# A four-stage transformer kernel on one Trainium2 core: other places in the written order, and two head groups to one bank of sums

## The chip, the core and the metric

One core of a Trainium2 chip (trn2) runs the kernel. Its engines work side by side and each takes its instructions in the order in which the program gives them: PE (TensorE, matrix products), DVE (VectorE), ACT (ScalarE), POOL (GpSimd) and SP (SyncE, which here only issues transfers). They wait for each other through semaphores. The metric is device time in microseconds (us), median of several runs.

## The reference

Input x has 8 batches of 512 rows and 128 columns. Four stages each add the layer norm of their result to x:

```
x = x + LN(attention(LN(x)))     16 heads of 8 columns, bias -|i-j| * 0.5^h
x = x + LN(lora_ffn(LN(x)))      base product + 8 routed rank-8 updates
x = x + LN(wkv(LN(x)))           time-decay scan over the 512 rows
x = x + LN(moe(LN(x)))           8 experts, hidden 512, the best 2 of 8 kept
attention: softmax(q k^T / sqrt(8) + bias) v, per head, then an output product
```

All is float32 in and out. The softmax divides by the sum of its exponentials.

## The kernel before, in words

The kernel writes out by hand one order for all engines. `make_plan` (L96) gives each step a place (a number), sorts the steps by place, and `run_plan` (L231) lets each engine run its share of the steps in this one order. A place is no time: it only says which step stands ahead of which in an engine's queue. One unit of place is a slot. A batch has 16 slots (`STEPS`), and batch b starts at place 16 b. A step named at -12 for batch 2 stands at 32 - 12 = 20.

**Attention.** In a slot PE makes four products q k^T for the row maxima (`event`, L846, 128x512, one head and one block of 128 rows each). DVE adds the bias and takes the maximum of each (L1120), in four banks of PSUM in turn for as long as no expert works. Six slots later (`LAG`) PE makes the transposed products, ACT takes the exponential (L709), POOL multiplies the diagonal block by its bias (L617), and `weigh_values` (L904) multiplies by v. The first batch gets its stacked q and k from 16 `build` steps on PE (L880) that ACT copies out; later batches get them through DRAM (`store_parts`, `stack`).

**The sums.** `v_aug` holds for each head its 8 columns of v and a column of ones, so that the product gives the weighted values and, in a ninth row, the sum of the exponentials. The four heads of a group are computed side by side in one bank (`BANK_PV`), at partitions 0, 32, 64 and 96. After the four slots of a group ACT copies the bank to `heads_t` (`head_out`, L712), PE turns it with four transposes (`head_transpose`, L916, rows of L920), and DVE divides (`head_norm`, L1135). So each batch has four copies, 16 transposes and four divisions. The next group's first product waits for the copy.

**The chain.** The other steps of a batch (`CHAIN`, or `SPREAD_CHAIN` for batches 0 and 7, L64 to L73) follow its attention: output product, the three norms between the stages, the LoRA stage, the wkv stage, the gate. A norm is made of statistics on DVE (`stats_*`), powers and products on POOL (`rsqrt_shift`, L571, or `rsqrt_twice`, L577, both at the place of the statistics) and four ACTIVATEs on ACT (`normalize`, L719, at the place `norm_*`), which wait for POOL. Transposes and products of all these steps go through one bank (`misc`), so each waits until the one before it in the plan has been read.

**Preparation.** `PREPARE` (L60) holds load, norm, q, k, the split into three bf16 parts and v of the next batch, at places some 18 to 6 ahead of its start. The experts of batch b begin at place 16 b + 46. From there PE has two hidden blocks per slot besides.

**Constants.** `tables` (place 3.3) makes the matrix `fold` on DVE from the loaded identity and waits for all small loads and for ACT's `td`. Eight `fold` steps (3.6 to 7.1) multiply the experts' first weights by it: PE, then a copy by ACT, in `misc`. `keep_busy` issues products without use ahead of the start.

Of the kernel before, what the change touches and what calls it, by code (L numbers as in the profile page):

```python
# [10 lines left out]
ALU = mybir.AluOpType  # L11
# [3 lines left out]
P = 128  # L15
# [40 lines left out]
LAG = 6  # L56
MOE_AT = 46
ROW_RING = 3

PREPARE = [  # L60
    (-18.0, "load_x"), (-15.5, "stats_a"), (-15.0, "norm_a"), (-14.1, "ht_a"), (-13.4, "q_mm"), (-13.1, "k_mm"),
    (-12.9, "split_rest"), (-12.6, "split_mid"), (-12.5, "split_low"), (-12.2, "store_parts"), (-6.4, "v_mm"),
    (20.0, "load_skip")]
CHAIN = [  # L64
    (23.9, "heads_all"), (24.4, "attn_mm"), (24.9, "res_a"), (25.4, "stats_b"), (25.9, "norm_b"),
    (26.4, "lora_t"), (26.9, "route"), (27.4, "outer"), (27.9, "outer_t"), (28.6, "lora_mm"), (28.9, "stats_bo"),
    (29.4, "res_b"), (29.9, "stats_c"), (30.9, "norm_c"), (31.6, "wkv_t"), (31.65, "delta"),
    (31.9, "mix_k"), (32.1, "wkv_k"), (32.4, "mix_v"), (32.6, "wkv_v"), (32.9, "mix_r"), (33.1, "wkv_r"),
    (33.15, "wkv_num"), (33.6, "wkv_gate"), (34.1, "wkv_mul"), (34.4, "wkv_out"), (34.9, "stats_co"),
    (35.4, "res_c"), (35.9, "stats_d"), (36.4, "norm_d"), (36.9, "moe_t"), (37.4, "gate"),  # L70
    (37.9, "share"), (38.4, "share_t")]

SPREAD_CHAIN = [  # L73
    (23.9, "heads_all"), (24.9, "attn_mm"), (25.5, "res_a"), (26.0, "stats_b"), (26.6, "norm_b"), (27.4, "lora_t"),
    (28.4, "route"), (28.9, "outer"), (29.9, "outer_t"), (30.9, "lora_mm"), (31.3, "stats_bo"), (31.9, "res_b"),
    (32.4, "stats_c"), (33.4, "norm_c"), (33.9, "wkv_t"), (33.95, "delta"), (34.6, "mix_k"), (34.9, "wkv_k"),
    (35.2, "mix_v"), (35.9, "wkv_v"), (36.3, "mix_r"), (36.6, "wkv_num"), (36.9, "wkv_r"), (37.5, "wkv_gate"),
    (38.3, "wkv_mul"), (38.9, "wkv_out"), (39.4, "stats_co"), (40.0, "res_c"), (40.5, "stats_d"), (41.2, "norm_d"),
    (41.9, "moe_t"), (42.9, "gate"), (43.4, "share"), (43.9, "share_t")]
# [3 lines left out]
STACKS_AT, STACKS_EVERY, STACKS_EVERY_FIRST = -9.9, 0.4, 0.7  # L83
BUILDS = 2 * PAIRS
# [11 lines left out]
def make_plan():  # L96
# [146 lines left out]
def layer_norms_attention_lora_wkv_moe_kernel(nc, t):  # L243
    ctx = ExitStack()
    with ctx:
# [164 lines left out]
        def _(sp):  # L410
# [48 lines left out]
            def load_skip(b):  # L459
                if b > 0:  # L460
                    sp.wait_ge(S["res_a"], at(b, 0, 1))
                fetch(x_skip, b, "x_skip_loaded")

# [71 lines left out]
        def _(pool):  # L535
            def constants(_):
# [102 lines left out]
        def _(act):  # L639
# [153 lines left out]
        def _(pe):  # L793
# [216 lines left out]
        def _(dve):  # L1010
# [123 lines left out]

            def head_norm(b, g):  # L1135
                cols = tiles(misc).rearrange("p t (h c) -> p t h c", c=32)
                dve.wait_ge(S["misc_ready"], use("head_t", b, g) + 1)
                dve.reciprocal(inv_sum[:], cols[:, :, :, DH]).then_inc(S["inv_s"], 1)
                dve.wait_ge(S["inv_s"], at(b, g + 1, GROUPS))
                dve.tensor_tensor(heads[:, :, HG * g:HG * g + HG, :], cols[:, :, :, 0:DH],  # L1140
                                  inv_sum[:].unsqueeze(3).to_broadcast([P, NT, HG, DH]), ALU.mult
                                  ).then_inc(S["misc_free"], 1)

# [196 lines left out]
```

## Time and profile before

| | |
|---|---|
| median of 3 runs | 1082.83 us (1082.77 to 1083.33) |
| the profiled execution: its time | 1086.06 us |
| its span, first to last instruction | 1084.3 us |
| mean granted clock of PE, share of full | 0.954 |
| busy: PE, DVE, ACT, POOL | 987, 624, 595, 478 us |

Busy time is counted over the whole span, so it averages over stages with different limits; the views by stretch show these. A row of an engine's timeline gives start, duration, line, operation, tiles, count, and in brackets how long the engine was idle ahead of it and what ended that. "Idle before" in a grouped row is the sum of such times. The granted clock is 1.0 at 2.4 GHz and 0.5 at 1.2 GHz.

### The profile page before, as it was taken

To read this page: it belongs to the slowest core of one execution; us is meant where nothing else is said; L and a number is where in the kernel's file an instruction comes from. 1 tells how busy PE (TensorE), PEld (TensorE's weight loads), DVE (VectorE), ACT (ScalarE), POOL (GpSimd) and SP (SyncE) were. 2 spreads that over 40 slices of the span, in tenths; PEclk is the share of its full clock that TensorE was granted. 3 is DMA by queue.
4 is the path that set the end of the run, shared out by engine and by line. 5 is a ranking of instruction groups with operands and counts; after the bars stand their busy time and mean duration, and the time that the engine had idled before them with its cause. 6 is when DMAs were issued, how large, how long until landed. Compare 5 with 4: busy or idle time off the path is not lost.

```text
span 1084.3 us, 13925 instructions
## 1 busy us (share of the span) xinstructions
PE 986.8 (91%) x4176; PEld 363.1 (33%) x4176; DVE 623.7 (58%) x2076; ACT 594.9 (55%) x1148; POOL 477.7 (44%) x871
## 2 busy tenths in 40 slices
PE   6887877668899999999999999999999999989997
PEld 2221222123233332333333433333233333444443
DVE  2568565794685657666776568566766562234100
ACT  4547655544566655765575556656465555444332
POOL 5225544642554454644564356445444544232110
PEclk8979887885999999999999999999999999999999
DMA  2312310010112110221112101201100111110110
GB/s 58 114 38 70 104 49 15 26 43 19 49 31 76 32 49 31 55 65 49 30 50 54 50 26 39 70 31 40 40 21 2 39 40 31 30 39 11 41 48 10
DMA packets 42306, 46.46 MB, mean 43 GB/s; under 512 B 7804, under 2 KB 31599, under 8 KB 40879
## 3 DMA queue, kind: packets, MB, share of 16 engines
q1 hardware_dynamic: 42230, 45.57, 15.4%
q8 instruction: 33, 0.54, 0.2%
q14 instruction: 43, 0.34, 0.1%
HBM read 37.40 MB, written 7.73 MB: 42 GB/s over the span
## 4 chain that ended last, share of the span: by engine, by line
PE 69%; DVE 16%; issue 4%; ACT 3%; SPq 3%; POOL 3%; DMA 2%; POOLq 0%; DVEq 0%; ACTq 0%
PE ps L795 64%; DVE biased L1120 5%; PE ps L806 2%; SPq L440 1%; DVE mixed L1197 1%; PE ps L920 1%; DVE normed_do L1087 1%; DVE x_res L1087 1%; DMA k_stack<-qk_parts_dram 1%; DVE den L1205 1%; PE ps L902 1%; DVE num L1209 1%; ACT probs L709 1%; DVE stats_do L1077 1%; DVE x_attn L1087 1%
## 5 line engine op out<-in xcount | busy, mean ns | idle before, releaser
L1120 DVE CUSTOM_DVE_ANT_0 biased<-ps,band 128x512 bf16<-128x512 f32 x512 | 329.9, 683 | 212.5 <-PE ps L795 212.2
L617 POOL TENSOR_TENSOR probs<-probs,near 128x128 f32<-128x128 f32 x512 | 244.9, 486 | 356.4 <-ACT probs L709 349.8
L709 ACT ACTIVATE probs<-ps 128x512 f32<-128x512 f32 x512 | 277.4, 596 | 49.0 <-PE ps L795 48.3
L765 ACT ACTIVATE hidden<-ps 128x512 f32<-128x512 f32 x256 | 152.6, 596 | 237.3 <-PE ps L795 237.0
L795 PE MATMUL ps<-hidden,w 128*128 128x512 f32 x512 | 280.0, 629 | 0.0
L795 PE MATMUL ps<-x_share,w 128*128 128x512 f32 x512 | 263.1, 595 | 0.3 <-POOL x_share L628 0.2
L795 PE MATMUL ps<-q_stack,k_stack 62*128 62x512 bf16 x512 | 165.2, 399 | 18.8 <-ACT probs L709 17.3
L795 PE MATMUL ps<-k_stack,q_stack 60*128 60x512 bf16 x512 | 163.8, 401 | 15.7 <-DVE maxima L1120 14.9
L795 PE MATMUL ps<-probs,v_aug 128*9 128x512 f32 x1024 | 143.4, 634 | 3.2 <-POOL probs L617 3.2
L795 PEld LDWEIGHTS ps<-hidden,w 128*128 128x128 f32 x512 | 82.3, 188 | 148.7 <-issue 100.2
L795 PEld LDWEIGHTS ps<-x_share,w 128*128 128x128 f32 x512 | 90.3, 190 | 81.9 <-issue 80.4
L628 POOL TENSOR_TENSOR x_share<-x_row,h_t_d 128x512 f32<-128x512 f32 x64 | 81.7, 1278 | 68.6 <-PE ps L795 54.8
L795 PEld LDWEIGHTS ps<-k_stack,q_stack 60*128 60x128 bf16 x512 | 32.2, 95 | 165.3 <-issue 93.3
L795 PEld LDWEIGHTS ps<-q_stack,k_stack 62*128 62x128 bf16 x512 | 31.4, 95 | 44.3 <-ACT probs L709 35.0
L1077 DVE BATCH_NORM_STATS2 stats_do<-normed_do 128x6 f32<-128x128 f32 x32 | 7.0, 280 | 65.2 <-ACT normed_do L642 65.2
L1120 DVE DVE_READ_ACCUMULATOR2_ANT maxima<- 128x1 f32 x512 | 41.6, 81 | 0.0
L1130 DVE TENSOR_SCALAR max_parts<-ps 16x128 bf16<-16x128 f32 x32 | 8.7, 273 | 48.8 <-PE ps L902 48.8
L795 PEld LDWEIGHTS ps<-probs,v_aug 128*9 128x9 f32 x1024 | 15.3, 89 | 53.6 <-issue 37.8
L596 POOL TENSOR_TENSOR qk<-qk,qk_parts 128x512 f32<-128x512 f32 x16 | 18.3, 1159 | 23.0 <-ACT qk_parts L680 18.5
L1218 DVE RECIPROCAL den<-den 128x512 f32<-128x512 f32 x8 | 26.8, 3353 | 0.3
L920 PE MATMUL ps<-ident,heads_t 128*128 128x128 f32 x128 | 21.1, 290 | 5.8 <-ACT heads_t L717 5.1
L920 PEld LDWEIGHTS ps<-ident,heads_t 128*128 128x128 f32 x128 | 16.1, 148 | 22.8 <-issue 12.1
(233 smaller groups left out, 970.5 us busy)
## 6 DMA issues: line engine op xcount, KB each, us to landing
x_row<-shares SPq DMA_DIRECT2D x64, 256.0 KB, 3.5
qk_parts_dram<-qk_parts SPq DMA_DIRECT2D x84, 64.0 KB
q_stack<-qk_parts_dram SPq DMA_DIRECT2D x42, 128.0 KB
k_stack<-qk_parts_dram SPq DMA_DIRECT2D x42, 128.0 KB
w<-in_w SPq DMA_DIRECT2D x16, 256.0 KB, 4.3
x_in<-in_x SPq DMA_DIRECT2D x8, 256.0 KB, 4.7
q_stack<-max_parts SPq DMA_DIRECT2D x128, 2.0 KB
x_skip<-in_x SPq DMA_DIRECT2D x8, 256.0 KB, 3.0
```

The costliest lines, as they stand in the source:

```text
L596: pool.tensor_tensor(qk[i][:], qk[i][:], qk_parts[i][:, 0, :], ALU.subtract).then_inc(S["qk_rest1"], 1)
L617: pool.tensor_tensor(block_, block_, near[:, head(g, r), :], ALU.mult).then_inc(S["near_done"], 1)
L628: pool.tensor_tensor(x_share[:, n % 2, :], x_row[:, n % ROW_RING, :], h_t_d[:, b % 2, :], ALU.mult).then_inc(S["x_share_s"], 1)
L709: act.activation(probs[:, step % 2, r, :], ps[:, BANK_EXP[v % 2], :], ACT.Exp, scale=SLOPES[head(step // NT, r)]).then_inc(S["exp_done"], 1)
L765: act.activation(hidden[:, n % 2, :], ps[:, bank_of_block(k), :], ACT.Relu).then_inc(S["hidden_s"], 1)
L795: return pe.matmul(out, lhs, rhs, start=start, stop=stop, skip_group_check=True, **kw)
L806: last = pe.transpose(misc[:, i * P:(i + 1) * P], src(i), ident[:])
L920: last = pe.transpose(misc[:, i * P:(i + 1) * P], heads_t[:, i * P:(i + 1) * P], ident[:])
L1077: last = dve.bn_stats(stats[n][:, i, :], src[:, i, :])
L1087: last = dve.scalar_tensor_tensor(out[:, i, :], normed[n][:, i, :], rstd[n][:, i:i + 1], base[:, i, :], ALU.mult, ALU.add)
L1120: dve.tensor_tensor_reduce(biased[:, u % 4, :], ps[:, bank_of_max(UNITS * b + u), :], band[:, (NT - 1 - i) * P:(NT - 1 - i) * P + SEQ], 1. ...
L1218: dve.reciprocal(den[:], den[:]).then_inc(S["winv_s"], 1)
```

## The change

Three things.

1. **Places.** The chains of batches 0 and 1 get lists of their own, as do the preparations of batches 1 to 4, their `stack` transfers, the 16 `build` steps and the eight `fold` steps. `tables`, `fold_gate`, `b1_rows`, `bias_out` and `centre` move too. The chain of batch 7 keeps the places of `SPREAD_CHAIN`, those of batches 2 to 6 the places of `CHAIN`. One product is added to `keep_busy`.
2. **Couples.** Two groups of heads share the bank of sums. A cell of `v_aug` now holds 27 columns for two heads: 9 for the first, 9 zeros, 9 for the second. The first group's product takes columns 0 to 17 (its values and zeros), the second's 9 to 26 (zeros and its values). Both accumulate into the same 18 rows. `head_out`, `head_t` and `head_norm` run twice a batch where they ran four times. `values` copies v with two ACTIVATEs where it had one.
3. **x_skip** is gone: the residual is loaded into `x_attn` and added in place. `load_skip` waits for `res_b` of the batch before where it waited for `res_a`.

Core of the diff (lists of places cut to what the prediction speaks of; a list's numbers are relative to 16 b):

```diff
+PREPARE_OF = {
...
+    1: [
+        (-38.8, "load_x"), (-16.05, "stats_a"), (-14.3, "norm_a"), (-13.6, "ht_a"), (-12.31, "q_mm"), (-12.3, "k_mm"),
...
+    2: [
+        (-22.4, "load_x"), (-20.25, "stats_a"), (-18.3, "norm_a"), (-17.35, "ht_a"), (-13.57, "q_mm"),
...
+    3: [
+        (-25.5, "load_x"), (-22.66, "stats_a"), (-21.39, "norm_a"), (-20.7, "ht_a"), (-17.81, "q_mm"),
...
+CHAIN_OF = {
+    0: [
+        (23.55, "heads_all"), (24.1, "attn_mm"), (24.25, "res_a"), (24.5, "stats_b"), (25.5, "norm_b"),
...
+        (29.6, "stats_bo"), (30.25, "res_b"), (30.8, "stats_c"), (32.05, "norm_c"), (32.45, "wkv_t"),
...
+        (38.33, "stats_co"), (39.54, "res_c"), (39.99, "stats_d"), (40.88, "norm_d"), (40.94, "moe_t"),
...
+    1: [
+        (24, "heads_all"), (24.09, "attn_mm"), (24.52, "res_a"), (25.69, "stats_b"), (26.23, "norm_b"),
...
+        (31.15, "stats_bo"), (31.35, "res_b"), (31.42, "stats_c"), (34.32, "norm_c"), (34.98, "wkv_t"),
...
+STACKS_OF = {
...
+        -9.5, -8.7, -5.61, -5.53, -5.33, -5.04, -4.52, -3.95, -3.83, -3.83, -1.61, -0.35],
...
+BUILDS_AT = [
+    -10.8, -10.2, -8.25, -7.45, -4.12, -3.18, -3.16, -3.04, 0.03, 0.73, 0.86, 1.98, 2.2, 2.67, 3.59, 3.61]
+FOLDS_AT = [1, 3.4, 3.95, 5.12, 5.69, 6.36, 9.55, 10.37]
...
-    add(3.3, "tables", 0)
+    add(-1.1, "tables", 0)
     for e in range(EXPERTS):
-        add(3.6 + 0.5 * e, "fold", 0, e)
...
+        add(FOLDS_AT[e], "fold", 0, e)
...
-        add(-11.9 + 0.05 * k if k < 4 else 0.25 + 0.2 * (k - 4), "build", 0, k)
+        add(BUILDS_AT[k], "build", 0, k)
...
-            if (b, name) == (1, "load_x"):
-                at = -27.5 - base
...
+        for c in range(COUPLES):
+            add(base + HG * (2 * c + 1) + LAG + 4.92, "head_out", b, c)
+            add(base + HG * (2 * c + 1) + LAG + 5.4, "head_t", b, c)
...
-        v_aug = sb("v_aug", [P, 2, NT, HEADS, DH + 1])
+        v_aug = sb("v_aug", [P, 2, NT, HEADS // 2, 3 * SUM_ROWS])
...
-                from_misc("v_mm", b, v_aug[:, b % 2, :, :, 0:DH], src=misc.rearrange("p (t h d) -> p t h d", t=NT, d=DH))
...
+                for sub in range(2):
+                    to = v_aug[:, b % 2, :, :, 2 * SUM_ROWS * sub:2 * SUM_ROWS * sub + DH]
+                    last = act.activation(to.rearrange("p t (x r) d -> p (t x) r d", r=2), src[:, :, sub], ACT.Copy)
...
+                c, sub = g // 2, g % 2
+                if j == 0 and sub == 0 and (b > 0 or g > 0):
+                    pe.wait_ge(S["heads_t_s"], at(b, c, COUPLES))
...
+                    values = v_aug[:, b % 2, j, cell, SUM_ROWS * sub:SUM_ROWS * sub + 2 * SUM_ROWS]
+                    last = mm(ps[32 * r:32 * r + 2 * SUM_ROWS, BANK_PV, :], values, probs[:, s % 2, r, :],
+                              start=(sub == 0 and j == 0), stop=(sub == 1 and j == NT - 1), tile_position=(0, 32 * r))
...
-                add_residual(b, "ao", x_skip, x_attn, "res_a")
+                add_residual(b, "ao", x_attn, x_attn, "res_a")
```

## Rows read from the trace of the kernel before

**Rows 1.** Windows: stretch; busy (count) of PE, PEld, DVE, ACT, POOL; clock; DMA.

```profile
28.60:73.60 45.00, 38.24 (x127) 10.70 (x126) 25.25 (x79) 22.25 (x44) 9.95 (x16) 0.85 0.27 80
73.60:101.90 28.30, 24.00 (x151) 6.51 (x149) 25.35 (x87) 18.82 (x36) 14.70 (x32) 0.94 0.21 62
101.90:192.40 90.50, 68.28 (x358) 20.50 (x355) 57.86 (x202) 54.35 (x104) 45.38 (x90) 0.83 0.23 61
192.40:284.70 92.30, 66.88 (x338) 23.32 (x331) 67.91 (x231) 44.10 (x87) 43.78 (x90) 0.78 0.13 37
284.70:900.00 615.30, 599.15 (x2653) 216.90 (x2656) 402.56 (x1303) 369.01 (x717) 303.94 (x550) 1.00 0.15 41
```

**Rows 2.** DVE: first maximum of slot 0 (timeline), and all maxima (groups).

```profile
28.59 0.69 DVE L1120 CUSTOM_DVE_ANT_0 biased<-ps,band 128x512 bf16<-128x512 f32 x1 [18.09 <-PE ps L795]
...
L1120 DVE CUSTOM_DVE_ANT_0 biased<-ps,band 128x512 bf16<-128x512 f32 x512 | 329.9, 683 | 212.5 <-PE ps L795 212.2
```

**Rows 3.** Waits of PE from 0 to 297 us: total, times, longest.

```profile
PE ps L795 <- ACT probs L709: 17.3, 17, 3.2
PE ps L795 <- DVE maxima L1120: 12.6, 16, 3.7
PE ps L920 <- ACT heads_t L717: 5.1, 7, 1.4
```

**Rows 4.** Groups by form, 297 us to the end: head transposes.

```profile
L920 PE MATMUL ps<-ident,heads_t 128*128 128x128 f32 x88 | 13.2, 273 | 0.0
```

**Rows 5.** Timeline of PE at 348 us: start to start.

```profile
348.16 0.60 PE L920 MATMUL ps<-ident,heads_t 128*128 128x128 f32 x4
348.60 1.02 PE L795 MATMUL ps<-x_share,w 128*128 128x512 f32 x2
```

**Rows 6.** Groups by form, whole span: weight loads of 9, 16 and 128 columns, ACT.

```profile
L795 PEld LDWEIGHTS ps<-probs,v_aug 128*9 128x9 f32 x1024 | 15.3, 89 | 53.6 <-issue 37.8 <-POOL probs L617 15.8
...
L902 PEld LDWEIGHTS ps<-ident,maxima 128*16 128x16 f32 x32 | 2.8, 88 | 34.6 <-issue 22.6 <-DVE maxima L1120 12.0
...
L795 PEld LDWEIGHTS ps<-x_share,w 128*128 128x128 f32 x512 | 90.3, 190 | 81.9 <-issue 80.4 <-POOL x_share L628 1.0 <-ACT hidden L765 0.2
...
L642 ACT ACTIVATE v_aug<-ps 128x512 f32<-128x512 f32 x8 | 4.8, 595 | 2.7 <-PE ps L795 2.7
...
L647 ACT ACTIVATE near<-band 128x128 f32<-128x128 f32 x16 | 3.3, 293 | 5.3 <-DVE band L1038 5.3
```

**Rows 7.** Windows, 2 us behind the arrival of the experts' first weights; DMA share last but one.

```profile
38.00:40.00 2.00, 2.00 (x12) 0.84 (x10) 1.17 (x3) 0.94 (x3) 0.00 (x0) 1.00 0.07 22
```

**Rows 8.** Timelines: SP's queue, DVE, then PE with two builds' pitch and the first fold.

```profile
28.98 0.42 SPq L412 DMA_DIRECT2D x_in<-in_x  x1
29.45 4.02 SPq L445 DMA_DIRECT2D w<-in_w  x8
...
32.02 0.87 DVE L1077 BATCH_NORM_STATS2 stats_a<-x_in 128x6 f32<-128x128 f32 x4 [2.12 <-DMA x_in<-in_x]
...
23.76 0.39 PE L795 MATMUL ps<-den,delta 12*128 12x512 bf16 x1
...
25.90 0.38 PE L795 MATMUL ps<-den,delta 12*128 12x512 bf16 x1
...
49.57 2.05 PE L795 MATMUL ps<-w,fold 128*128 128x512 f32 x2 [2.48 <-DVE fold L1058]
```

**Rows 9.** Timelines of POOL, ACT and PE at 106 to 108 us.

```profile
106.02 0.20 POOL L569 TENSOR_TENSOR shift_a<-shift_a,rstd_a 128x4 f32<-128x4 f32 x1
...
106.26 1.65 ACT L722 ACTIVATE normed_a<-x_in,shift_a,rstd_a 128x128 f32<-128x128 f32 x4 [2.28 <-POOL shift_a L569]
...
108.44 0.61 PE L795 MATMUL ps<-q_stack,k_stack 62*128 62x512 bf16 x1 [3.00 <-ACT probs L709]
```

**Rows 10.** Windows: the sum over five half-clock stretches, and a sixth stretch.

```profile
sum 40.80, PE 31.66 PEld 9.42 DVE 15.49 ACT 22.82 POOL 17.08; mean PE 6.33 PEld 1.88 DVE 3.10 ACT 4.56 POOL 3.42
...
257.40:271.00 13.60, 10.83 (x45) 5.78 (x45) 7.12 (x25) 5.16 (x11) 2.74 (x6) 0.50 0.02 3
```

More of the change, by code:

```diff
@@ L20 @@
 GROUPS = HEADS // HG
+COUPLES = GROUPS // 2
+SUM_ROWS = DH + 1
 EXPERTS, HID = 8, 512
@@ L60 @@
 PREPARE = [
-    (-18.0, "load_x"), (-15.5, "stats_a"), (-15.0, "norm_a"), (-14.1, "ht_a"), (-13.4, "q_mm"), (-13.1, "k_mm"),
+    (-18, "load_x"), (-15.5, "stats_a"), (-15, "norm_a"), (-14.1, "ht_a"), (-13.4, "q_mm"), (-13.1, "k_mm"),
     (-12.9, "split_rest"), (-12.6, "split_mid"), (-12.5, "split_low"), (-12.2, "store_parts"), (-6.4, "v_mm"),
-    (20.0, "load_skip")]
-CHAIN = [
[L65 to L79, printed above, removed]
+    (20, "load_skip")]
@@ new lines @@
+PREPARE_OF = {
+    0: [
+        (-18, "load_x"), (-15.5, "stats_a"), (-15, "norm_a"), (-14.1, "ht_a"), (-13.4, "q_mm"), (-13.1, "k_mm"),
+        (-12.9, "split_rest"), (-12.6, "split_mid"), (-12.5, "split_low"), (-12.55, "v_mm"), (20, "load_skip")],
+    1: [
+        (-38.8, "load_x"), (-16.05, "stats_a"), (-14.3, "norm_a"), (-13.6, "ht_a"), (-12.31, "q_mm"), (-12.3, "k_mm"),
+        (-11.87, "split_rest"), (-11.75, "split_mid"), (-10.76, "split_low"), (-10.4, "store_parts"), (-8.53, "v_mm"),
+        (20, "load_skip")],
+    2: [
+        (-22.4, "load_x"), (-20.25, "stats_a"), (-18.3, "norm_a"), (-17.35, "ht_a"), (-13.57, "q_mm"),
+        (-12.55, "k_mm"), (-10.42, "split_rest"), (-10.03, "split_mid"), (-9.9, "split_low"), (-9.41, "store_parts"),
+        (-7.43, "v_mm"), (20, "load_skip")],
+    3: [
+        (-25.5, "load_x"), (-22.66, "stats_a"), (-21.39, "norm_a"), (-20.7, "ht_a"), (-17.81, "q_mm"),
+        (-17.44, "k_mm"), (-14.41, "split_rest"), (-13.88, "split_mid"), (-11.94, "split_low"),
+        (-11.13, "store_parts"), (-5.62, "v_mm"), (20, "load_skip")],
+    4: [
+        (-27.05, "load_x"), (-21.75, "stats_a"), (-17.35, "norm_a"), (-17.11, "ht_a"), (-16.72, "q_mm"),
+        (-14.76, "k_mm"), (-14.68, "split_rest"), (-13.45, "split_mid"), (-12.82, "split_low"),
+        (-10.29, "store_parts"), (-5.86, "v_mm"), (20, "load_skip")]}
@@ new lines @@
+CHAIN = [
+    (23.9, "heads_all"), (24.4, "attn_mm"), (24.9, "res_a"), (25.4, "stats_b"), (25.9, "norm_b"), (26.4, "lora_t"),
+    (26.9, "route"), (27.4, "outer"), (27.9, "outer_t"), (28.6, "lora_mm"), (28.9, "stats_bo"), (29.4, "res_b"),
+    (29.9, "stats_c"), (30.9, "norm_c"), (31.6, "wkv_t"), (31.65, "delta"), (31.9, "mix_k"), (32.1, "wkv_k"),
+    (32.4, "mix_v"), (32.6, "wkv_v"), (32.9, "mix_r"), (33.1, "wkv_r"), (33.15, "wkv_num"), (33.6, "wkv_gate"),
+    (34.1, "wkv_mul"), (34.4, "wkv_out"), (34.9, "stats_co"), (35.4, "res_c"), (35.9, "stats_d"), (36.4, "norm_d"),
+    (36.9, "moe_t"), (37.4, "gate"), (37.9, "share"), (38.4, "share_t")]
@@ new lines @@
+CHAIN_OF = {
+    0: [
+        (23.55, "heads_all"), (24.1, "attn_mm"), (24.25, "res_a"), (24.5, "stats_b"), (25.5, "norm_b"),
+        (26.55, "lora_t"), (26.85, "route"), (27.2, "outer"), (28.2, "outer_t"), (29.35, "lora_mm"),
+        (29.6, "stats_bo"), (30.25, "res_b"), (30.8, "stats_c"), (32.05, "norm_c"), (32.45, "wkv_t"),
+        (32.55, "delta"), (33.19, "mix_k"), (33.24, "wkv_k"), (33.59, "mix_v"), (34.29, "wkv_v"), (34.79, "mix_r"),
+        (35.24, "wkv_r"), (35.54, "wkv_num"), (36.23, "wkv_gate"), (36.78, "wkv_mul"), (38.18, "wkv_out"),
+        (38.33, "stats_co"), (39.54, "res_c"), (39.99, "stats_d"), (40.88, "norm_d"), (40.94, "moe_t"),
+        (41.82, "gate"), (42.34, "share"), (44, "share_t")],
+    1: [
+        (24, "heads_all"), (24.09, "attn_mm"), (24.52, "res_a"), (25.69, "stats_b"), (26.23, "norm_b"),
+        (27.35, "lora_t"), (27.73, "route"), (27.86, "outer"), (29.09, "outer_t"), (29.48, "lora_mm"),
+        (31.15, "stats_bo"), (31.35, "res_b"), (31.42, "stats_c"), (34.32, "norm_c"), (34.98, "wkv_t"),
+        (35.05, "delta"), (35.45, "mix_k"), (35.53, "wkv_k"), (35.54, "mix_v"), (35.83, "wkv_v"), (36.42, "mix_r"),
+        (37.48, "wkv_r"), (37.49, "wkv_num"), (38.02, "wkv_gate"), (38.43, "wkv_mul"), (39.22, "wkv_out"),
+        (39.44, "stats_co"), (39.51, "res_c"), (40.49, "stats_d"), (40.77, "norm_d"), (41.48, "moe_t"),
+        (41.68, "gate"), (41.77, "share"), (42.73, "share_t")],
+    7: [
+        (23.9, "heads_all"), (24.9, "attn_mm"), (25.5, "res_a"), (26, "stats_b"), (26.6, "norm_b"), (27.4, "lora_t"),
+        (28.4, "route"), (28.9, "outer"), (29.9, "outer_t"), (30.9, "lora_mm"), (31.3, "stats_bo"), (31.9, "res_b"),
+        (32.4, "stats_c"), (33.4, "norm_c"), (33.9, "wkv_t"), (33.95, "delta"), (34.6, "mix_k"), (34.9, "wkv_k"),
+        (35.2, "mix_v"), (35.9, "wkv_v"), (36.3, "mix_r"), (36.9, "wkv_r"), (36.6, "wkv_num"), (37.5, "wkv_gate"),
+        (38.3, "wkv_mul"), (38.9, "wkv_out"), (39.4, "stats_co"), (40, "res_c"), (40.5, "stats_d"), (41.2, "norm_d"),
+        (41.9, "moe_t"), (42.9, "gate"), (43.4, "share"), (43.9, "share_t")]}
@@ L143, in make_plan @@
             first = block_at(b, HB * e)
-            add(max(block_at(b, 0) - 1.5, first - 5.0), "share_row", b, e)
+            add(max(block_at(b, 0) - 1.5, first - 5), "share_row", b, e)
             add(first - (1.3 if e > 0 else 0.8), "x_share", b, e)
@@ L285, in layer_norms_attention_lora_wkv_moe_kernel @@
         minus_half, eps, zeros = (sb(n, [P, NT]) for n in ("minus_half", "eps", "zeros"))
-        x_in, x_skip, x_attn = (sb(n, [P, NT, D]) for n in ("x_in", "x_skip", "x_attn"))
+        x_in, x_attn = (sb(n, [P, NT, D]) for n in ("x_in", "x_attn"))
         x_res = [sb(f"x_res{k}", [P, NT, D]) for k in range(3)]
@@ L460, in load_skip @@
                 if b > 0:
[L461 to L462 removed]
+                    sp.wait_ge(S["res_b"], at(b, 0, 1))
+                fetch(x_attn, b, "x_skip_loaded")
             in_rows = [t["parts"][i].rearrange("k p n -> (k p n)").rearrange("(two k d h n) -> two k d h n", two=2, k=3, d=DH, n=SEQ)
@@ L547, in constants @@
                 last.then_inc(S["picked_cleared"], 1)
-                pool.memset(v_aug[:, :, :, :, DH:DH + 1], 1.0)
+                cells = v_aug[:].rearrange("p a t c w -> p (a t c) w")
+                pool.memset(cells[:, :, SUM_ROWS:2 * SUM_ROWS], 0.0)
+                for ones in (DH, 2 * SUM_ROWS + DH):
+                    pool.memset(cells[:, :, ones:ones + 1], 1.0)
                 pool.memset(lora_b[:], 0.0).then_inc(S["zeroed"], 1)
@@ L1133, in max_parts_, with head_norm @@
                                          ).then_inc(S["misc_free"], 1)
-            def head_norm(b, g):
+            def head_norm(b, c):
                 cols = tiles(misc).rearrange("p t (h c) -> p t h c", c=32)
[L1137 to L1142, printed above, removed]
+                dve.wait_ge(S["misc_ready"], use("head_t", b, c) + 1)
+                dve.reciprocal(inv_sum[:], cols[:, :, :, DH:2 * SUM_ROWS:SUM_ROWS]).then_inc(S["inv_s"], 1)
+                dve.wait_ge(S["inv_s"], at(b, c + 1, COUPLES))
+                for sub in range(2):
+                    first = HG * (2 * c + sub)
+                    last = dve.tensor_tensor(heads[:, :, first:first + HG, :], cols[:, :, :, SUM_ROWS * sub:SUM_ROWS * sub + DH],
+                                             inv_sum[:, :, :, sub:sub + 1].to_broadcast([P, NT, HG, DH]), ALU.mult)
+                last.then_inc(S["misc_free"], 1)
             def attn_bias(b):
```

57 lines of the change are left out of this document (29 added, 28 removed).

## The prediction, made before the changed kernel ran

> **What bounds the kernel now.** I read the windows by stage first. From 284.7 to 900 us PE is busy 599.15 of 615.3 us (97%) at clock 1.00 [rows 1]. There only less work on PE shortens the time; an order can give back no more than the 16 us of idle time. Ahead of 284.7 us nothing is full: PE is busy 68.28 of 90.5 us and 66.88 of 92.3 us in the two stretches from 101.9 us, at clocks 0.83 and 0.78, DVE 57.86 and 67.91 us [rows 1]. Only slots 8 to 16 (73.6 to 101.9 us) are near a limit, with DVE busy 25.35 of 28.3 us [rows 1]. So the first 285 us wait, and they wait in chains. The new places touch this part alone (the last is in batch 4's preparation); the couples touch all batches.
>
> Next is the list of PE's waits. To 297 us PE waits 17.3 us for exponentials (17 times), 12.6 us for maxima and 5.1 us for `heads_t` [rows 3]. The timelines show how the longest arise. At 106.02 us POOL makes the last operand of `norm_a` of batch 2; ACT has stood idle 2.28 us for it, because in its queue the norm stands ahead of the next exponentials. It then normalises for 1.65 us, and PE, which has only two banks for these scores, has waited 3.00 us at 108.44 us [rows 9]. The same shape returns four times by 245 us, with norms of b, a, c and d, at about 3 us each. In the old places a norm stands 0.5 to 1.0 slot behind its statistics, and a slot takes 28.3 / 8 = 3.5 us, later 90.5 / 16 = 5.7 us [rows 1]. At each such wait the clock falls to half: five stretches, 40.8 us together, with PE busy 31.66 us in them [rows 10].
>
> **The couples.** 32 groups of four transposes become 16. Where PE is full, a group costs from its start to the next start 348.60 - 348.16 = 0.44 us [rows 5]; its busy time shows 0.60 us, as matmuls overlap. Behind 297 us are 88 transposes [rows 4], 22 groups, of which 11 go: 11 x 0.44 = 4.8 us, straight on the path. Ahead of 297 us five groups go, for between nothing and 5 x (0.44 + 0.7 of wait, 5.1 us over 7 times [rows 3]) = 5.7 us. I take 2, since PE has slack there.
>
> The weight loads of `v_aug` grow from 9 to 18 columns. A load of 9 takes 89 ns, one of 16 takes 88, one of 128 takes 190 ns [rows 6]. I take 0, as 16 is the nearest row; the bound is the slope from 16 to 128, (190 - 88) / 112 = 0.9 ns a column, 8 ns for 9 columns, 8 us over 1024 loads if none were hidden. The moving side stays at 512 columns.
>
> The Trainium skill, TensorE: Matmul & The Clock Gate, section LDWEIGHTS (loading the stationary operand), speaks against this part: the time of a load goes with its number of columns, over 1.2 GHz. By it 9 more columns are an estimated 7.5 ns, 7.7 us over 1024 loads, and the sum below would be up to 7.7 us worse. The trace does not agree between 9 and 16 columns, 89 and 88 ns [rows 6].
>
> ACT's copy of v becomes two of half size. 512 columns take 595 ns, 128 take 293 ns [rows 6], so 256 lie near 0.39 us and two cost about 0.2 us more, eight times; ACT is rid of 16 copies of `heads_t` for it. The zeros, the residual added in place and the later wait of `load_skip` I cost at nothing: `res_b` of the batch before stands at most at 15.4 of a batch, `load_skip` at 20, the sum that needs it at 24 or later. If that cover were gone, a load's 3.0 us (28.98 to 32.02 us [rows 8]) would show per batch. This part: -6.8 us, bounds +3 and -10.5.
>
> **The start, slots 0 to 8.** It runs from 28.6 to 73.6 us, 45 us, with DVE busy 25.25 and PE 38.24 at clock 0.85 [rows 1]. The folds start at 49.57 us behind a wait of 2.48 us for `fold`, at half clock (2.05 us for one [rows 8], against 1.02 us for a pair of the same form at full clock [rows 5]), each behind ACT's copy of the last. The new places put `tables` ahead of slot 0 and the folds from 1 to 10.4.
>
> This moves waits. DVE's first maximum now stands behind `tables` and behind `stats_a` of batch 1, whose load is now behind the eight 256 KB weight transfers on SP's queue. These take 4.02 us to issue [rows 8], and their data is in by 38 us: the share of DMA is 0.07 from there [rows 7]. So x arrives near 39 us, not at 32.02 us [rows 8], and with 0.87 us of statistics and some 0.3 of their aggregation slot 0 starts at about 40.2 us, 11.6 us later than 28.59 us [rows 2]. PE has 11 of the 16 builds ahead of that, at (25.90 - 23.76) / 2 = 1.07 us each [rows 8], where it had four.
>
> What is left: PE's work in these slots at full clock is 38.24 less some 5.5 us (clock 0.85 means 13.5 us at half, mostly busy). Seven more builds are out of it (7.5 us) and three folds (3 us): 22 us. DVE's is 32 maxima at 329.9 / 512 = 0.64 us [rows 2], 20.6 us. Overlapped, with 5 us of interlock through `misc`, slot 8 starts near 40.2 + 27.3 = 67.5 us instead of 73.6: -6 us. Bounds: +5, if PE's waits are as dense as now; -12, if the larger of the two works alone sets it. Slots 8 to 16 stay DVE-bound; two folds and batch 2's statistics enter and `stats_a` of batch 3 stays out, so 0, give or take 2.
>
> **The norms, slots 16 to 46.** `norm_a` of batch 2 now stands 1.95 slots behind its statistics, that of batch 3 1.27 (both were 0.5), `norm_b` of batch 0 1.0 (0.6), its `norm_c` 1.25 (1.0), `norm_d` 0.89 (0.7). What has to be covered is ACT's 2.28 us of idleness; the 1.65 us of the norm itself stay in ACT's queue [rows 9]. I take 1.5 us off each of five waits, 7.5 us. Then the clock should fall less: full recovery is half of 31.66 us, 15.8 us [rows 10]. I take 60%, 9.5 us, since waits for maxima remain and can cost the clock as well. Sum -17 us, bounds 0 and -31. Batch 1's chain is spread from 14.5 to 18.7 slots, which eases the queue through `misc` at 257 to 271 us, 10.83 us busy at half clock [rows 10]: -2, bounds 0 and -5.4. It ends at place 58.7, still ahead of its experts at 62. The `stack` transfers go later (batch 1's last at 15.65), but the last waiting step ahead of them on SP's queue is the third `max_t` of the batch before, as it is now, so they are issued where they were: nothing; uncovered, one costs some 3 us.
>
> **Sum.** -6.8 - 6 - 17 - 2 = -32 us. The profiled execution takes 1086.06 us, 1.8 around its span and 3.2 above the median; the difference is taken over to the median: 1082.8 - 32 = 1051 us. All ends together are 1091 us and 1083 - 10.5 - 12 - 31 - 5.4 = 1024 us.
>
> **Rivals.** (1) The waits only move: new collisions on the same in-order queues replace the five, and only couples and start come: -6.8 - 6 = -13, 1070 us. For it: places are no times, and an order that helps at one slot length may hurt at another. Against: ACT idle for POOL is pure loss, and any distance over 2.3 us more cures it. (2) The slack closes further, until DVE is busy 80% from slot 16 to 284.7 us: (57.86 + 67.91) / 0.8 = 157 us where 183 pass, -26, with -12 at the start and the couples' -6.8: 1038 us. (3) Slower: the late start isn't made up. Slot 0 begins 11.6 us later, eight slots take 45 us as now, and only the couples come: 1083 + 11.6 - 6.8 = 1088 us. It decides if slots 0 to 8 need more than 73.6 - 40.2 = 33 us plus the couples' 7. Against it: DVE's 25.25 us [rows 1] hold work that moves ahead. (4) The change doesn't do what it says: places change which step stands first, but each engine finds the same last wait, and the couples' share ahead of 297 us is slack: -4.8 - 2, 1078 us with loads of `v_aug` a little longer.
>
> **Chances.** Forecast (1043 to 1062) 0.52; rival 1 (1062 to 1076) 0.20; rival 2 (below 1043) 0.17; rival 3 0.07; rival 4 0.04. A measurement of this kernel tells about 0.2%, 2.2 us, from no change. Faster 0.90, same 0.03, slower 0.07. The range 1031 to 1074 leaves out rivals 3 and 4 and the edges of 1 and 2.
>
> **What would show it.** Right: 64 head transposes, weight loads of `v_aug` at 89 ns, a batch in the full stretch 0.9 us shorter; slot 0 near 40 us and slot 8 before 70; ACT's idle time ahead of the norms shrinks, PE's waits for exponentials fall from 17.3 to some 10 us, and the half-clock time from 101.9 to 284.7 us falls from 71 us (2 x 0.17 x 90.5 + 2 x 0.22 x 92.3 [rows 1]) to about 40. Wrong: a first maximum past 42 us, waits for `k_stack` or `x_in` at a batch's start, half-clock stretches as long as now.

## The result, and the profile after

The changed kernel takes 1049.6 us (median, 1048.84 to 1053.23), the kernel before 1083.1 us in the same series. The ratio is 0.9697, 95% interval 0.9674 to 0.972: 33 us, 3%. The forecast was 1051 us. All ratios below are to the kernel before; a difference in us is a difference of ratios times 1083, and between two changed kernels it is uncertain by 3.2 to 3.9 us, worked out from their intervals.

The windows of the changed kernel, in the columns of [rows 1] and for the same steps: from slot 0 (40.75 us), slots 4, 8 and 12 to slot 16 (101.90), then to slot 32 (172.70), to a boundary some 7 us into the first experts (250.80), and from there into the full stretch.

```profile
40.75:60.80 20.05, 16.79 (x48) 4.77 (x49) 10.57 (x36) 10.11 (x18) 4.23 (x7) 0.78 0.00 1
60.80:72.10 11.30, 10.06 (x49) 3.30 (x48) 10.40 (x35) 6.73 (x15) 5.56 (x10) 1.00 0.24 66
72.10:87.00 14.90, 12.26 (x74) 2.93 (x72) 14.23 (x53) 10.58 (x21) 7.59 (x18) 1.00 0.40 97
87.00:101.90 14.90, 12.88 (x73) 3.14 (x72) 11.53 (x38) 10.35 (x22) 8.39 (x19) 0.89 0.15 52
101.90:172.70 70.80, 58.07 (x336) 18.10 (x333) 56.33 (x204) 47.64 (x93) 40.35 (x86) 0.95 0.24 68
172.70:250.80 78.10, 62.93 (x345) 20.92 (x347) 64.07 (x216) 48.17 (x97) 46.62 (x89) 0.89 0.18 52
250.80:863.00 612.20, 592.41 (x2604) 212.86 (x2601) 399.55 (x1299) 362.43 (x706) 303.12 (x551) 1.00 0.14 41
```

Slot 16 starts at 101.9 us in both traces: up to there nothing was won. Slots 16 to 32 take 70.8 us where they took 90.5 [rows 1], at clock 0.95 instead of 0.83. The first hidden block of the experts comes at 244.0 us instead of 277.9, so 33.9 of the 37.2 us by which the two traces' spans differ are won between slots 16 and 46. From there to the end 3.3 us are left. DVE is busy 56.33 + 64.07 = 120.4 of the 148.9 us from slot 16 to 250.8 us, 81%; in the kernel before it was 57.86 + 67.91 of 182.8 us, 69% [rows 1].

PE's waits to 270 us, in the columns of [rows 3], and the groups that answer to [rows 4] and [rows 6]:

```profile
PE ps L850 <- DVE maxima L1180: 7.0, 9, 2.0
PE ps L958 <- DVE maxima L1180: 6.1, 7, 1.4
PE ps L850 <- ACT probs L764: 4.9, 11, 0.9
...
PE ps L980 <- ACT heads_t L772: 0.5, 3, 0.2
```

```profile
L850 PEld LDWEIGHTS ps<-probs,v_aug 128*18 128x18 f32 x1024 | 17.3, 96 | 49.1 <-issue 36.1 <-POOL probs L667 13.0
L980 PE MATMUL ps<-ident,heads_t 128*128 128x128 f32 x64 | 9.9, 277 | 0.8 <-ACT heads_t L772 0.5 <-ACT qk L692 0.2
L751 ACT ACTIVATE v_aug<-ps 128x256 f32<-128x256 f32 x16 | 5.4, 395 | 2.8 <-PE ps L850 2.8
```

The waits for exponentials went from 17.3 to 4.9 us, none is longer than 0.9 us, and the half-clock time between slot 16 and the first experts from 71 to 24 us. ACT's idle time ahead of the norms to 300 us gives a part of the reason. Groups by form, before and then after:

```profile
L722 ACT ACTIVATE normed_a<-x_in,shift_a,rstd_a 128x128 f32<-128x128 f32 x16 | 6.6, 483 | 7.0 <-POOL shift_a L569 7.0
L722 ACT ACTIVATE normed_c<-x_res,shift_c,rstd 128x128 f32<-128x128 f32 x8 | 3.3, 482 | 5.6 <-POOL shift_c L569 5.6
L722 ACT ACTIVATE normed_b<-x_attn,shift_b,rstd_b 128x128 f32<-128x128 f32 x8 | 3.3, 481 | 4.5 <-POOL shift_b L569 4.5
...
L722 ACT ACTIVATE normed_d<-x_res,shift_d,rstd_d 128x128 f32<-128x128 f32 x4 | 1.6, 483 | 3.9 <-POOL shift_d L569 3.9
```

```profile
L777 ACT ACTIVATE normed_a<-x_in,shift_a,rstd_a 128x128 f32<-128x128 f32 x20 | 8.2, 486 | 3.5 <-POOL shift_a L619 3.5
L777 ACT ACTIVATE normed_b<-x_attn,shift_b,rstd_b 128x128 f32<-128x128 f32 x8 | 3.3, 487 | 1.4 <-POOL shift_b L619 1.4
L777 ACT ACTIVATE normed_c<-x_res,shift_c,rstd 128x128 f32<-128x128 f32 x8 | 3.3, 488 | 2.3 <-POOL shift_c L619 2.3
...
L777 ACT ACTIVATE normed_d<-x_res,shift_d,rstd_d 128x128 f32<-128x128 f32 x4 | 1.6, 484 | 0.0
```

21.0 us of idle time became 7.2. The last column is the one to read: the time of one norm is the same. What this part is worth by itself is measured below (`norms_only`).

### The profile page after: what moved, and what is told of

The parts are those of the page before. It is cut to its first block, busy times and chain, and to the rows that moved or that the text cites. A ratio compares the mean times of both kernels' runs of the same rounds, so it can differ in the third digit from the quotient of the medians.

```text
span 1047.1 us, 13728 instructions
## 1 busy us (share of the span) xinstructions
PE 965.1 (92%) x4111; PEld 355.0 (34%) x4113; DVE 613.9 (59%) x2060; ACT 586.7 (56%) x1140; POOL 476.1 (45%) x873
## 4 chain that ended last, share of the span: by engine, by line
PE 68%; DVE 17%; issue 4%; SPq 3%; ACT 3%; POOL 2%; DMA 2%; POOLq 0%; DVEq 0%; ACTq 0%
PE ps L850 65%; DVE biased L1180 7%; PE ps L861 2%; SPq L487 1%; DVE mixed L1259 1%; DVE normed_do L1147 1%; ACT probs L764 1%; DMA q_stack<-max_parts 1%; DMA x_in<-in_x 1%; PE ps L958 1%; DVE stats_do L1137 1%; DVE den L1267 1%; DVE x_attn L1147 0%; DVE x_res L1147 0%; DVE stats_a L1137 0%
## 5 line engine op out<-in xcount | busy, mean ns | idle before, releaser
L667 POOL TENSOR_TENSOR probs<-probs,near 128x128 f32<-128x128 f32 x512 | 242.2, 482 | 307.8 <-ACT probs L764 301.6
L850 PE MATMUL ps<-q_stack,k_stack 62*128 62x512 bf16 x512 | 162.0, 392 | 6.8 <-ACT probs L764 4.9
L850 PE MATMUL ps<-probs,v_aug 128*18 128x512 f32 x1024 | 139.2, 616 | 1.3 <-POOL probs L667 1.2
L678 POOL TENSOR_TENSOR x_share<-x_row,h_t_d 128x512 f32<-128x512 f32 x64 | 81.8, 1280 | 74.1 <-PE ps L850 55.1
L850 PEld LDWEIGHTS ps<-probs,v_aug 128*18 128x18 f32 x1024 | 17.3, 96 | 49.1 <-issue 36.1
L958 PE MATMUL ps<-ident,maxima 128*16 128x128 f32 x32 | 8.7, 272 | 16.0 <-DVE maxima L1180 7.7
L692 ACT ACTIVATE normed_ao<-ps 128x512 f32<-128x512 f32 x16 | 9.6, 597 | 23.1 <-PE ps L850 23.0
```

What stands on the lines that cost most here:

```text
L667: pool.tensor_tensor(block_, block_, near[:, head(g, r), :], ALU.mult).then_inc(S["near_done"], 1)
L678: pool.tensor_tensor(x_share[:, n % 2, :], x_row[:, n % ROW_RING, :], h_t_d[:, b % 2, :], ALU.mult).then_inc(S["x_share_s"], 1)
L850: return pe.matmul(out, lhs, rhs, start=start, stop=stop, skip_group_check=True, **kw)
L958: pe.transpose(ps[0:HG * NT, BANK_MISC, 0:P], maxima[:, g % 2, :], ident[:]).then_inc(S["misc_ready"], 1)
```

## The experiments

### The two parts alone

`couples_only` is the changed kernel with the old lists of places; `places_only` is the old kernel with the new ones.

```diff
 couples_only: head_out, head_t per couple, 18-column weights; PREPARE, CHAIN, SPREAD_CHAIN as before
 places_only:  head_out, head_t per group, 9-column weights; all lists of places new
```

> Only the couples (two head groups to one bank), in the old places. My sum: 4.8 us behind 297 us and about 2 ahead of it, so 1083 - 7 = 1076 us, 64 head transposes. The trace of the changed kernel gives 3.4 us less from the first expert block to the end, which would make it 1083 - 3.4 - 2 = 1078 us. Rival: the zeros and the wider weight loads eat the gain, 1083 us or above.

> Only the new places, with four head groups a batch as before. If the two parts add up: 1083 - 33.5 + 6 = 1055 us, slot 0 near 41 us, half-clock time from slot 16 on as short as with both. Rival: the places need the couples (fewer head transposes and copies in the queues), then clearly above 1058 us.

Measured: couples 0.9955 (0.9933 to 0.9976), -4.9 us; places 0.9799 (0.9778 to 0.9821), -21.8 us. The sum is -26.7 us, both together give -32.8: some 6 us come only with both, rather more than the three intervals allow for by chance (about 4). The rival of `couples_only` fails. That of `places_only` holds: 0.9799 is 1061 us (1059 to 1064), above its 1058. In its trace the new places lose 3.9 us in slots 8 to 16 without the couples (71.7 to 105.4 us against 72.1 to 101.9), with the clock at 0.63 from 83 to 101.5 us where the changed kernel has 0.91. But five other kernels whose plan is the changed one's up to slot 16 take 29.4 to 32.0 us for these slots, so less than 2 of the 3.9 us lie outside what such traces differ by anyhow. What the couples give the places is open.

The couples' share can be read in the full stretch, one batch each, windows of the kernel before, the changed one and `couples_only`:

```profile
395.00:511.80 116.80, 113.81 (x510) 41.47 (x508) 77.50 (x254) 71.07 (x138) 58.53 (x107) 1.00 0.17 46
```

```profile
359.60:475.80 116.20, 112.95 (x502) 40.92 (x500) 77.33 (x256) 70.30 (x137) 58.03 (x107) 1.00 0.16 47
```

```profile
389.00:505.20 116.20, 112.92 (x502) 40.93 (x500) 77.12 (x252) 70.22 (x137) 58.32 (x107) 1.00 0.17 46
```

PE has 0.86 us less to do, as reckoned (2 x 0.44), but the batch is only 0.6 us shorter. PE's wait for DVE's last division ahead of `heads_all` went from 0.6 to 0.9 us, in both kernels with couples; the last couple has two groups to divide.

### The weight loads

```diff
-                    values = v_aug[:, b % 2, j, cell, SUM_ROWS * sub:SUM_ROWS * sub + 2 * SUM_ROWS]
+                    values = v_aug[:, b % 2, j, cell, SUM_ROWS * sub:3 * SUM_ROWS]
+                    rows = (3 - sub) * SUM_ROWS
...
```

> The changed kernel with 27 columns of v_aug in the first group's products and 18 in the second's (the added nine rows of sums are read by nobody): 512 of the 1024 loads are 9 columns wider. By the trace a load of 9 columns takes 89 ns and one of 18 takes 96. If time goes with columns from here: 27 columns near 103 ns, 512 x 7.5 ns = 4 us more busy time of the loads, and 0 to 3 us more in the end, 1050 to 1053 us. Rival: the step from 89 to 96 ns is one of its own, 27 columns take 96 ns as well and the time doesn't move.

```profile
L850 PEld LDWEIGHTS ps<-probs,v_aug 128*27 128x27 f32 x512 | 9.6, 104 | 26.0 <-issue 19.2 <-POOL probs L667 6.7
L850 PEld LDWEIGHTS ps<-probs,v_aug 128*18 128x18 f32 x512 | 8.7, 97 | 23.6 <-issue 17.1 <-POOL probs L667 6.4
```

9, 18 and 27 columns take 89, 97 and 104 ns, and the ratio 0.9703 (0.9682 to 0.9724) is the changed kernel's. So 9 more columns cost a load 7 to 8 ns. My row of 16 columns at 88 ns was a transpose's load, and no measure for these. The Trainium skill (TensorE: Matmul & The Clock Gate, LDWEIGHTS) puts a load at its columns over 1.2 GHz. Its slope, an estimated 7.5 ns for 9 columns, agrees with these rows; its whole time does not: 18 columns would take an estimated 15 ns, and they take 96 to 97. The measurement decides.

The price did not reach the end. The ratio alone cannot exclude the 3.8 us of 512 wider loads; the full stretch can. PE's output products of two batches, in the changed kernel and then in `wide_loads`:

```profile
436.29 1.05 PE L850 MATMUL ps<-wo,heads_all_t 128*128 128x128 f32 x8
552.52 1.05 PE L850 MATMUL ps<-wo,heads_all_t 128*128 128x128 f32 x8
```

```profile
438.99 1.05 PE L850 MATMUL ps<-wo,heads_all_t 128*128 128x128 f32 x8
555.27 1.05 PE L850 MATMUL ps<-wo,heads_all_t 128*128 128x128 f32 x8
```

A batch takes 116.23 us and 116.28 us with 64 wider loads: 0.05 us, where 64 x 7.5 ns = 0.48 us would show if none were hidden.

### The start

`start_old` gives the changed kernel the old places of builds, folds, constants and of batch 1's preparation. `x_first` only moves batch 1's load ahead of the weights; `x_first_fold` moves the first fold too.

```diff
 x_first:
-        (-38.8, "load_x"), (-16.05, "stats_a"), (-14.3, "norm_a"), (-13.6, "ht_a"), (-12.31, "q_mm"), (-12.3, "k_mm"),
+        (-43.5, "load_x"), (-16.05, "stats_a"), (-14.3, "norm_a"), (-13.6, "ht_a"), (-12.31, "q_mm"), (-12.3, "k_mm"),
 x_first_fold, besides:
-FOLDS_AT = [1, 3.4, 3.95, 5.12, 5.69, 6.36, 9.55, 10.37]
+FOLDS_AT = [2.3, 3.4, 3.95, 5.12, 5.69, 6.36, 9.55, 10.37]
```

> The changed kernel with the old start: builds, folds, tables, the small constants, batch 1's preparation and its stack transfers in their old places. The traces of both kernels reach slot 16 at 101.9 us, so the new start should be worth nothing: 1050 us, within 2 us, with slot 16 near 102 us. Rival (the step as I had put it): the start is worth 6 us or more, 1056 us and above, since its folds behind each other let the clock fall.

> The changed kernel, but batch 1's x is loaded ahead of the eight weight transfers on SP's queue, as before the change. If the late arrival of x (DVE idle 5.80 us, PE idle 1.87 and 2.05 us, then the clock at half from 39.5 to 49.8 us) is what ate the start's gain: slot 0 near 34 us and 3 to 7 us off the end, 1043 to 1047 us. Rival: slot 0 comes earlier but the first fold, which waits for the weights until 38 us, holds PE all the same, and slot 8 stays near 72 us: 1050 us.

> The changed kernel with batch 1's x loaded ahead of the weights, and the first fold at 2.3 instead of 1, so that PE has slots 1 and 2 and two builds ahead of its wait for the weights. With x first alone PE still waited 2.05 us for the weights at 38.95 us and the clock was at half from 40.4 to 50.7 us. If these two waits are the start's loss, the clock stays up, slot 8 comes before 67 us and 4 to 6 us come off: 1044 to 1046 us. Rival: what is won at slot 8 is lost again by slot 46, as the later waits don't depend on it: 1048 to 1050 us.

What the changed kernel does there, timelines of DVE and then PE:

```profile
39.56 0.87 DVE L1137 BATCH_NORM_STATS2 stats_a<-x_in 128x6 f32<-128x128 f32 x4 [5.80 <-DMA x_in<-in_x]
```

```profile
38.31 1.13 PE L850 MATMUL ps<-w,fold 128*128 128x512 f32 x2 [1.87 <-DMA w<-in_w]
41.48 2.44 PE L850 MATMUL ps<-k_stack,q_stack 60*128 60x512 bf16 x4 [2.05 <-DVE maxima L1180]
```

PE has its eleven builds behind it by 36.4 us, waits 1.87 us for the weights, then 2.05 us for the first maxima. The clock is at half from 39.5 to 49.8 us, and slots 0 to 4 take 20 us at 0.78 [first window above]. The clock falls at 39.5 us, behind the first of these waits and as the second begins. With x first, PE still waits at the fold, and the clock is at half from 40.4 to 50.7 us:

```profile
38.95 1.13 PE L850 MATMUL ps<-w,fold 128*128 128x512 f32 x2 [2.05 <-DMA w<-in_w]
```

With the fold moved as well, slots 0 to 8 run at full clock:

```profile
34.70:65.20 30.50, 25.83 (x105) 8.10 (x104) 21.06 (x71) 18.58 (x35) 9.78 (x16) 1.00 0.19 62
```

| kernel | ratio (interval) | against the changed one | slot 0 | slot 8 | slot 16 | first experts |
|---|---|---|---|---|---|---|
| changed | 0.9697 (0.9674 to 0.972) | | 40.8 | 72.1 | 101.9 | 244.0 |
| start_old | 0.9709 (0.9685 to 0.9733) | +1.3 us | 28.4 | 75.6 | 104.5 | 247.6 |
| x_first | 0.9681 (0.9659 to 0.9703) | -1.7 us | 35.3 | 70.8 | 100.3 | 245.9 |
| x_first_fold | 0.9653 (0.9634 to 0.9672) | -4.8 us | 34.7 | 65.2 | 97.0 | 242.4 |

The new start is worth 1.3 us, within the noise, as was expected from the traces. `x_first` is its rival: slot 0 comes 5.5 us earlier, slot 8 stays near 71 us, and its 1.7 us are noise. `x_first_fold` is the fastest of all kernels here: 1047.0 us median, 3.5% under the kernel before; against the changed kernel the two intervals just do not meet. Against `x_first` its 3.0 us are within the uncertainty. What is clear of it is the stretch itself: no half clock, and slot 8 at 65.2 us. The fold moved without x was not run, so it isn't shown that both moves are needed.

The times of single traces have their own spread. The six kernels with the changed one's plan up to slot 16 (the changed one, `wide_loads` and the four with old chains below) reach slot 8 at 71.2 to 74.1 us and slot 16 at 101.3 to 104.1 us. So the lead of `x_first_fold` at slots 8 and 16 is clear; differences of 3 us or less in the last two columns are not shown. Of the 4.9 us it leads at slot 16 its trace keeps 1.6 at the first experts, and the two traces' spans differ by 1.0 us, while the series differ by 4.8: the rival holds in part.

### The norms, the chains and the preparations

`norms_only` is the kernel before with five norms moved away from their statistics.

```diff
+            if b in (2, 3) and name in ("load_x", "stats_a"):
+                at -= 1.5
...
+            if b == 0:
+                at = {"norm_b": 27.2, "norm_c": 33.85, "norm_d": 41.8}.get(name, at)
```

> The kernel before with five norms moved away from their statistics and nothing else: batches 2 and 3 load and take statistics 1.5 slots earlier, norm_b, norm_c and norm_d of batch 0 stand 0.6, 0.45 and 0.6 slots later. Theory of the prediction (ACT idle for POOL costs PE and then the clock): PE's waits for exponentials fall from 17.3 us to under 12, and 10 to 17 us come off, 1066 to 1073 us. Rival: the five waits are replaced by others and the gain came from the spread of the whole chain: less than 4 us off, 1079 us or above.

0.9907 (0.9886 to 0.9928): -10.1 us, at the lower edge of the theory and clear of the rival. PE's waits:

```profile
PE ps L799 <- DVE maxima L1124: 12.2, 14, 3.7
PE ps L799 <- ACT probs L713: 6.5, 14, 1.4
```

17.3 us became 6.5, with the maxima's 12.6 nearly as they were, and the half-clock time from slot 16 on fell from 71 to 55 us. That is the mechanism of [rows 9] by itself, at some 60% of the 17 us that I had put down for it.

Two long waits stay. PE's timeline in the kernel before, and then in `norms_only`:

```profile
199.77 1.90 PE L795 MATMUL ps<-probs,v_aug 128*9 128x512 f32 x8 [3.02 <-POOL probs L617]
...
224.34 0.60 PE L795 MATMUL ps<-k_stack,q_stack 60*128 60x512 bf16 x1 [3.75 <-DVE maxima L1120]
```

```profile
191.51 1.90 PE L799 MATMUL ps<-probs,v_aug 128*9 128x512 f32 x8 [3.02 <-POOL probs L621]
...
216.07 0.60 PE L799 MATMUL ps<-k_stack,q_stack 60*128 60x512 bf16 x1 [3.75 <-DVE maxima L1124]
```

The first is the wait at `norm_c` of batch 0, one of my five. It is not a wait for ACT but for POOL's product, and on POOL this product stands behind the operations of `rsqrt_twice`, from 186.71 us on. The second stands behind DVE's reciprocal of the wkv stage. POOL and DVE of `norms_only`:

```profile
186.71 0.20 POOL L569 TENSOR_TENSOR shift_c<-zeros,moments_c 128x4 f32<-128x4 f32 x1 [2.27 <-DVE moments_c L1085]
...
190.59 2.52 POOL L621 TENSOR_TENSOR probs<-probs,near 128x128 f32<-128x128 f32 x6
```

```profile
212.11 3.35 DVE L1222 RECIPROCAL den<-den 128x512 f32<-128x512 f32 x1
```

Moving the norms away left both waits as long as they were.

The other way about, parts of the changed kernel were put back:

```diff
 chains_old:   CHAIN_OF = {0: <list of batch 7>, 7: ...}          (batch 1 takes CHAIN)
 chain0_old:   only 0: <list of batch 7>
 chain1_old:   only the entry 1 removed
 chain0_norms: as chain0_old, with norm_b at 27.2, norm_c at 33.85, norm_d at 41.8
 preps_old:    PREPARE_OF and STACKS_OF of batches 2 to 4 as before
```

> The changed kernel with the old chains of batches 0 and 1 (the preparations, start and couples stay new). If the chains carry most of what came off between slots 16 and 46 (34 us by the two traces): 15 to 22 us slower than the changed kernel, 1065 to 1072 us. Rival: the preparations carry it, 1050 to 1057 us.

> The changed kernel with the old preparations and stack transfers of batches 2 to 4 (chains, start and couples stay new). Two of the five long waits (norm_a of batches 2 and 3) come back, each some 3 us and a stretch at half clock: 8 to 14 us slower than the changed kernel, 1058 to 1064 us. Rival: the preparations matter little once the chains are spread, within 3 us of it.

> The changed kernel with batch 0's chain alone in its old places (the list that batch 7 keeps). Old chains for both batches cost 20.6 us. If it is the norms of batch 0 that stand too near their statistics: most of it, 12 to 17 us slower than the changed kernel, 1062 to 1067 us, with PE's waits for exponentials back over 9 us. Rival: batch 1's dense chain is what costs, and this stays within 5 us, 1050 to 1055 us.

> The changed kernel with batch 1's chain alone in its old dense places. I had given its spread 2 us (0 to 5.4). Theory of the prediction: 1051 to 1055 us. Rival: it carries 8 us or more of the 20.6, 1058 us and above, as its steps share one bank and meet the end of batch 0's chain.

> As with batch 0's old chain alone, but its norm_b, norm_c and norm_d 0.6, 0.45 and 0.6 slots later (nothing else of the chain moves). If the distance between statistics and norm is the whole effect, it gives back all of what that chain costs: within 3 us of the changed kernel, 1050 to 1053 us. Rival: the other places of the chain matter as much, and it gives back less than half.

| put back | ratio (interval) | slower than the changed one | half clock, slot 16 on |
|---|---|---|---|
| both chains | 0.9887 (0.9865 to 0.9908) | 20.6 us | 61 us |
| chain of batch 0 | 0.9811 (0.9786 to 0.9837) | 12.3 us | 37 us |
| the same, norms apart | 0.9769 (0.9743 to 0.9794) | 7.8 us | 27 us |
| chain of batch 1 | 0.9785 (0.9762 to 0.9808) | 9.5 us | 51 us |
| preparations 2 to 4 | 0.9824 (0.9805 to 0.9843) | 13.8 us | 44 us |

The chains add up: 12.3 + 9.5 = 21.8 against 20.6 together. Chains and preparations together make 34.4 us, more than the 27.9 that the places bring on top of the couples, so their shares overlap. In `chain0_old` the norms' distance gives back 4.5 of 12.3 us (uncertain by 3.9), under half: the rival there. What is still missing shows on PE's timeline of `chain0_norms`. These are the same two waits again, for POOL and for DVE. The other engines' timelines put them behind POOL's double `rsqrt` and DVE's reciprocal; no run moves either by itself, so their price stays open.

```profile
178.72 1.91 PE L849 MATMUL ps<-probs,v_aug 128*18 128x512 f32 x8 [2.37 <-POOL probs L666]
...
206.00 0.61 PE L849 MATMUL ps<-k_stack,q_stack 60*128 60x512 bf16 x1 [3.74 <-DVE maxima L1179]
```

In the changed kernel no wait between slots 16 and 46 is over 2.0 us, though DVE's reciprocal takes the same 3.35 us. With the old preparations the two norms of a come back with waits of 2.99 and 3.57 us (13.0 us of waits for exponentials in all). The 13.8 us fit that, but the run also puts back every other place of these preparations and the `stack` transfers, so the norms are not shown to be all of it. Which steps of batch 1's chain matter was not taken apart either.

## Why the prediction came out, step by step

**The total** was right, 1051 against 1049.6 us, and that it was so close is luck: misses cancel. By the traces slots 0 to 16 brought nothing where 6 us were forecast, slots 16 to 46 brought 33.9 where the sum had 17 + 2 + 2 (couples) = 21, and the rest 3.3 where it had 4.8. (These add up to 37.2 us, 3.7 more than the medians differ by.)

- **The couples**: -6.8 forecast, -4.9 alone (-2.6 to -7.3, so the sum itself is not refuted). The mechanism and the 0.44 us per group hold (0.86 us less PE work a batch). Missed was a wait ahead of `heads_all` that is 0.3 us longer. Loads of `v_aug` at 89 ns was wrong (96), but they stay hidden.
- **The start**: -6 forecast, -1.3 measured, and by slot 16 the traces show 0. Slot 0 at 40.2 us was right (40.8). The step that failed is "slot 8 starts near 67.5 us": it is 72.1. I took PE's work there at full clock. The builds end at 36.4 us, PE then waits twice, and the clock is at half for 10.3 us; that the first fold now waits for the weights had no term. `x_first_fold` takes both waits away and gets to 65.2 us. The other 1.5 us are in slots 8 to 16, 29.8 us where they took 28.3, within the 2 us that I had allowed.
- **The norms**: -17 forecast for five norms, -10.1 (-7.8 to -12.3) in the kernel before. ACT idle for POOL and PE waiting behind it were read rightly at four of the five. The step that failed is "the same shape returns four times": at `norm_c` PE waits for POOL itself, and these 3.02 us stay in `norms_only`. There the clock had also fallen at 195.9 us, ahead of the wait, which begins at 196.75 us. Nor were 2.28 us what had to be covered: at the norms of b, a, c and d ACT stood idle 4.53, 1.80, 4.13 and 3.89 us. Of the price of 17 us, the waits for exponentials came (10.8 us less, 7.5 forecast); the clock stayed at half for 55 us from slot 16 on where I had reckoned with about 40 for the whole change. The trace of `norms_only` gains 13.8 us between slot 16 and the first experts and loses 2.0 ahead of slot 16; that loss is no more than such traces differ by.
- **Batch 1's chain**: -2 forecast with an end of -5.4; it is 9.5 us. I bounded it by one half-clock stretch (257 to 271 us), while with the dense chain the clock is at half from 209.8 to 247.3 us, slots 40 to 45.
- **The other places** of batch 0's chain and of the preparations had no term. With its norms apart, batch 0's old chain still costs 7.8 us, and the preparations, of which the sum counted two norms (2/5 of 17, 6.8 us), cost 13.8.
- **Preparations, stacks, residual**: no wait of PE for `k_stack`, none for `x_attn`; for `q_stack` PE waits 1.4 us in all, 1.6 in the kernel before. The moved transfers show no wait of their own; no run moves them alone.
- Rival 1 (waits only move) holds for the start alone; rival 3, slower, needed the start to lose 11 us, and it lost none. Rival 2 named what happened from slot 16 on: the slack closes until DVE is busy 80%, it had 26 us for it, and DVE is busy 81% with 33.9 us won. It missed the time by 11 us, as its 12 us at the start did not come. Rival 4 is out: the changed places bring 21.8 us alone.

## What to carry to other kernels

Where several engines follow one written order, put a step that waits for another engine's result as far behind that engine's step as the result takes at the slot length of that stage, not at a constant distance: a short slot needs more places. That cures a wait for the norm; it does nothing for a product that stands behind the norm's own operations in the same queue. When a transfer or a first wait is moved, ask for every other step what it now waits for in the stretch until it lands: at the start, taking away one of two waits was worth nothing that could be told from noise, taking away both 4.8 us. And one stretch at half clock in the kernel before is no bound for what its cause costs: from 13.6 us of it I had worked out 5.4 us at most, and it was 9.5.

## What the runs showed of the hardware that was not expected

In `chain1_old` the granted clock stays at 0.50 for 37.5 us in one piece, with PE busy for 33.78 us of them; none of PE's waits in it is longer than 0.9 us, and one of 1.9 us ends at 209.3 us, just ahead of it:

```profile
209.80:247.30 37.50, 33.78 (x141) 15.70 (x141) 22.00 (x95) 17.20 (x37) 13.91 (x32) 0.50 0.12 28
```

In the changed kernel 203.4 to 240 us pass at 0.95 with PE busy 29.35 of 36.6 us, less of the time. So a low clock can last although PE's records show it busy 90% of the time. Part of that busy time is the low clock itself: the first fold takes 2.05 us at half clock [rows 8] and 1.13 us at full. If all of the 33.78 us shortened like this they would be some 17 to 19 us (an estimate), so the other engines may well be what sets the pace there. What lifts the clock again isn't settled by these runs.
